# A gated cross-attention and mixture-of-experts block: the steps of the attention stages in another order

## The chip, the cores and the metric

The kernel runs on one core of a Trainium2 chip. The metric is the device time of one execution in microseconds, of which the median of several runs is given. TensorE multiplies matrices, VectorE and ScalarE do elementwise work and empty the accumulators (PSUM), GpSimd does elementwise work in SBUF, and SyncE issues the transfers from and to DRAM.

## What is computed

The input has 128 sequences of 64 tokens with 128 features, and as many context rows. Two layers follow each other, each with a cross-attention and a mixture of experts, each behind a layer norm and added to the residual with a gate:

```
x = x + tanh(g_xattn[0]) * attention0(layernorm(x), ctx)   # 16 heads of 8, rotary, causal, padding mask
x = x + tanh(g_ffn[0])   * experts0(layernorm(x))          # 64 experts, 6 of them for each token, one shared
x = x + tanh(g_xattn[1]) * attention1(layernorm(x), ctx)   # 16 heads of 8, mask by key
x = x + tanh(g_ffn[1])   * experts1(layernorm(x))          # 8 experts, 2 of them for each token
```

An attention is `softmax(mask(q k^T) * scale) v`, then the output weight and its bias, with q from the normed x, and k and v from the context. Layer 0 adds a bias to q, k and v and rotates q and k; layer 1 does neither.

## The kernel before

The 128 sequences are handled in 64 pairs of 128 rows. Each attention stage is a software pipeline over pairs, written for each engine by hand as a function `step(p)`. `p.has(k)` says whether pair p + k exists, `p.n(k)` is its number, `p.parity(k)` picks one of two buffers. `run_steps` writes the first steps and the last ones out and puts the middle into a loop of two steps at a time. Engines meet only in counting semaphores: `need(eng, s["name"], n)` makes an engine wait until the event has come n times. All instructions of an engine run in the order in which they are written, so a wait holds all that stands behind it on its engine.

In step p of the kernel before, TensorE (`attn_pe`) does, in this order:

- it waits for the key blocks of pair p (GpSimd), its mask (VectorE) and for the shifted scores of pair p - 1 (which free the accumulator);
- the projections of pair p + 2 into ps_b (L840): four in stage 0 (q and k, plain and turned for the rotation), two in stage 1;
- the scores of pair p into ps_s: the mask term (L820) and the product (L824);
- the value projection of pair p + 1 (L851);
- the turning of the heads' output of pair p - 2 (L858);
- the turnings of the normed x and of the context of pair p + 3 into ps_a (L865, L866);
- the turning of the probabilities of pair p - 1 into ps_t, eight of them (L872);
- the output product of pair p - 2 (L876);
- the product of probabilities and values of pair p - 1 (L888), 32 small ones, which wait for `probs_t`.

ScalarE (`attn_act`) copies in each step: values into blocks (L1247), in stage 1 the projections (L1253), turned heads (L1257), turned inputs (L1261) and turned probabilities (L1265, all 1024 columns in one copy); then it takes the exponential (L1269). VectorE (`attn_dve`) multiplies the projections with cosine and sine in stage 0 (`rot_terms`, L1522), takes the row maximum (L1527), norms x of pair p + 4 (L1531), subtracts the maximum (L1537), adds the output product to the residual (L1543), takes statistics (L1546), makes the mask of pair p + 1 (L1553 in stage 0, L1555 in stage 1), and divides the product by the row sums (L1563, L1567). GpSimd (`attn_pool`) adds the output bias (L629), adds up the rotation (L635, L639) and spreads the keys into blocks (L645). SyncE (`attn_stream`) issues in step p the context of pair p (L431), waits for the mask of pair p - 2, and issues in stage 0 a fill of a buffer in DRAM (L436) and the key mask (L439), in stage 1 two halves of the mask (L443).

Of the kernel before, what the change touches and what calls it, by code (L numbers as in the profile page):

```python
# [29 lines left out]
ALU = mybir.AluOpType  # L30
AX = mybir.AxisListType

P = 128
# [4 lines left out]
PAIRS = B * S // P  # L38
# [98 lines left out]
def build(nc, A, rotary, out):  # L137
# [7 lines left out]
    with stack:  # L145
# [62 lines left out]
        def area(*shape, parts=P):  # L208
# [7 lines left out]
            elif len(shape) == 4:  # L216
# [20 lines left out]
                  for i in range(2) for h in range(2)]  # L237
# [134 lines left out]
        BEFORE[1].update(small_in=160, w_turned=5, attn_ready=1, cleared=CLEARED,  # L372
                         k_blocks=2 * PAIRS, v_blocks=2 * PAIRS,
                         ctx0=8 * PAIRS, ctx1=8 * PAIRS, keep0=8 * PAIRS, keep1=8 * PAIRS)
# [44 lines left out]
        def attn_stream(eng, L, s):  # L419
            had = BEFORE[L]  # L420
            if L == 0:
                eng.wait_ge(consts, CONSTS)
            fill = sent_dram.rearrange("(n p) d -> p n d", p=P)
            per_pair = ROW_BLOCKS // PAIRS

            def step(p):
                if not p.has():
                    return

                need(eng, s["turned_in"], p.n(-1), had["turned_in"])  # L430
# [15 lines left out]
            run_steps(eng, step, 0, 4, 59, PAIRS - 1, PAIRS)  # L446

# [163 lines left out]
        def attn_pool(eng, L, s):  # L611
# [12 lines left out]
            def step(p):  # L624
                if p.has(-2):
                    need(eng, s["x_mid"], p.n(-1), had["x_mid"])
                    need(eng, s["k_blocks"], p.times(2, 2) if p.has(1) else 2 * PAIRS, had["k_blocks"])
                    row = x_res[:, bass.ds(p.n(-2), 1), :].squeeze(1)
                    g.tensor_tensor(row, row, bias_o[:], ALU.add).then_inc(s["x_new"], 1)  # L629
                if p.has(2):  # L630
# [11 lines left out]
                    need(eng, s["qk"], p.n(1), had["qk"])  # L642
                    need(eng, s["x_new"], p.n(-1), had["x_new"])
                    for b in range(2):
# [3 lines left out]
                         .then_inc(s["k_blocks"], 1)  # L648
            run_steps(eng, step, -2, 4, 59, PAIRS + 1, PAIRS)

# [155 lines left out]
        def attn_pe(eng, L, s):  # L806
# [22 lines left out]
            def step(p):  # L829
                par = p.parity()  # L830
                if p.has():
                    need(eng, s["k_blocks"], p.times(2, 1), had["k_blocks"])
                    need(eng, s["masked"], p.n(1), had["masked"])
                    need(eng, s["shifted"], p.n(), had["shifted"])
                if p.has(2):
                    need(eng, s["xc_t"], p.n(3), had["xc_t"])
                    freed = "rot_terms" if L == 0 else "qk_rot"
                    need(eng, s[freed], p.n(2), had[freed])
                    for j in range(4 if L == 0 else 2):
                        mm = t.matmul(ps_b[:, P * j:P * j + P], wqk[:, j, :], xc_t[par][:, j % 2, :],  # L840
                                      start=True, stop=True)
                    mm.then_inc(s["projected"], 1)
                if p.has():
# [23 lines left out]
                if p.has(-1):  # L867
                    need(eng, s["exp"], p.n(), had["exp"])
                    need(eng, s["probs_t"], p.n(-1), had["probs_t"])
# [21 lines left out]
            run_steps(eng, step, -3, 4, 59, PAIRS + 1, PAIRS)  # L891

# [342 lines left out]
        def attn_act(eng, L, s):  # L1235
# [4 lines left out]
            def step(p):  # L1240
                par = p.parity()
                if p.has():
                    need(eng, s["v_projected"], p.n(1), had["v_projected"])
                    need(eng, s["pv"], p.n(-1), had["pv"])
                    for j in range(2):
                        rows = slice(S * j, S * j + S)
                        a.copy(v_blocks[par][rows, :, :, HD * j:HD * j + HD], ps_c[rows, 0:P].rearrange("p (b c d) -> p c b d", b=2, c=HP))\  # L1247
                         .then_inc(s["v_blocks"], 1)
                if L == 1 and p.has(2):
                    need(eng, s["projected"], p.n(3), had["projected"])  # L1250
                    need(eng, s["qk"], p.n(1), had["qk"])
                    need(eng, s["k_blocks"], p.times(2, 1), had["k_blocks"])
                    a.copy(qk_rot[par].rearrange("p q t -> p (q t)"), ps_b[:, 0:2 * P]).then_inc(s["qk_rot"], 1)  # L1253
                if p.has(-2):
# [257 lines left out]
        def attn_dve(eng, L, s):  # L1512
            had = BEFORE[L]
            v = nc.vector
            m = sm[L]

            def step(p):
                par = p.parity()
                if L == 0 and p.has(2):
                    need(eng, s["projected"], p.n(3), had["projected"])  # L1520
                    need(eng, s["rot_sum"], p.n(2), had["rot_sum"])
                    v.tensor_tensor(rot_terms, ps_b[:].rearrange("p (a q t) -> p a q t", a=2, q=2),  # L1522
                                    cos_sin[:].rearrange("p a b s -> p a (b s)").unsqueeze(2)
                                    .to_broadcast([P, 2, 2, P]), ALU.mult).then_inc(s["rot_terms"], 1)
                if p.has():
# [8 lines left out]
                if p.has():  # L1534
                    need(eng, s["row_max"], p.n(1), had["row_max"])
                    need(eng, s["p_turned"], p.n(-1), had["p_turned"])
                    v.tensor_tensor(scores[par], ps_s[:].rearrange("p (r k) -> p r k", k=S),  # L1537
                                    row_max[par].unsqueeze(2).to_broadcast([P, HEADS, S]), ALU.subtract)\
                     .then_inc(s["shifted"], 1)
                if p.has(-2):  # L1540
                    need(eng, s["y"], p.n(-1), had["y"])
                    row = x_res[:, bass.ds(p.n(-2), 1), :].squeeze(1)
                    v.tensor_tensor(row, ps_d[:, P:2 * P], row, ALU.add).then_inc(s["x_mid"], 1)  # L1543
                if p.has(-3):
                    need(eng, s["x_new"], p.n(-2), had["x_new"])
                    v.bn_stats(stats[:, bass.ds(p.n(-3), 1), :].squeeze(1),  # L1546
                               x_res[:, bass.ds(p.n(-3), 1), :].squeeze(1)).then_inc(m["stats_done"], 1)
                if p.has(1):
# [8 lines left out]
                if p.has(-1):  # L1557
# [11 lines left out]
                     .then_inc(s["heads_out"], 1)  # L1569
            run_steps(eng, step, -4, 4, 59, PAIRS + 2, PAIRS)  # L1570

# [593 lines left out]
```

## Time and profile before

| What | Value |
|---|---|
| Median of 3 runs | 2587.29 us (2580.23 to 2593.49) |
| Profiled execution, its own time | 2598.24 us |
| Its span in the profile | 2596.5 us |
| Mean granted clock of TensorE | 0.922 of full speed |
| Busy TensorE / VectorE / GpSimd / ScalarE | 2136.0 / 1642.0 / 1117.8 / 962.3 us |
| Product with values, stage 0, first to last start | 73.20 to 510.44 us |
| Product with values, stage 1, first to last start | 1517.45 to 1923.09 us |

The product with values runs once for each pair, so the distance of its starts is the length of a step. A row of the timeline gives the start, the time and the instruction, with the number of instructions merged into it; in brackets stands how long its engine was idle before it and whose end it waited for. The chain is followed back from the last instruction to what released it.

### The profile page before, as it was taken

The page shows a single profiled execution, that of the slowest core. Times are in us where ns is not written, and L with a number is a line of the kernel's source. Part 1 is how long each engine was busy: PE and PEld are TensorE (multiplying, and loading weights), DVE is VectorE, ACT ScalarE, POOL GpSimd, SP SyncE. Part 2 cuts the span into 40 slices and gives each one's busy share as a digit, 9 for nine tenths or more (in the row PEclk, how much of TensorE's full clock was granted, in tenths as well). Part 3 has the DMA queues.
Part 4 walks back from the last instruction along what each step waited for, and adds up shares of the span by engine and source line. Part 5 has one row for each costly group of instructions (what it writes and reads, how often), then busy time and mean ns, then how long its engine had stood idle before and what let it go on. Part 6 is the DMA issues. An engine that isn't in the chain of part 4 may idle for free.

```text
span 2596.5 us, 57055 instructions
## 1 busy us (share of the span) xinstructions
PE 2136.0 (82%) x16622; PEld 1620.8 (62%) x16623; DVE 1642.0 (63%) x4656; ACT 962.3 (37%) x1862; POOL 1117.8 (43%) x1440
## 2 busy tenths in 40 slices
PE   5788888766999999999999878888873079999991
PEld 3555555555666679996666555555563067788881
DVE  5566666688788866658888755555555245544445
ACT  3344444411222224442222255555541034444440
POOL 2455555400777700007776133333321756753330
PEclk8899999967999989999999999899985589999996
DMA  8122122101655554435666520000000111111117
GB/s 193 50 58 57 55 58 57 36 1 46 177 171 168 176 146 159 163 128 167 170 175 173 161 60 20 20 20 20 20 8 7 52 55 58 61 52 45 45 44 200
DMA packets 258098, 229.31 MB, mean 88 GB/s; under 512 B 56058, under 2 KB 195268, under 8 KB 257988
## 3 DMA queue, kind: packets, MB, share of 16 engines
q1 hardware_dynamic: 236996, 184.85, 25.4%
q0 software_dynamic: 20992, 43.10, 5.4%
q8 instruction: 56, 0.92, 0.2%
q14 instruction: 54, 0.44, 0.1%
HBM read 149.04 MB, written 78.78 MB: 88 GB/s over the span
## 4 chain that ended last, share of the span: by engine, by line
PE 63%; DMA 11%; DVE 9%; issue 8%; ACT 4%; SPq 3%; POOL 2%; DVEq 1%; POOLq 0%; ACTq 0%
PE ps_c L1037 8%; DMA arena<-in_ctx_dram 5%; PE ps_b L1200 5%; PE ps_a L888 3%; PE ps_s L824 3%; ACT arena L1265 3%; PE ps_b L840 3%; PE ps_t L872 3%; PE ps_a L1194 2%; DVE arena L1537 2%; PE ps_s L1053 2%; PE ps_s L935 2%; PE ps_s L934 2%; PE ps_t L934 1%; PE ps_t L936 1%
## 5 line engine op out<-in xcount | busy, mean ns | idle before, releaser
L678 POOL DMA_INDIRECT xs_norm<-routed_results,wqk x192 | 192.2, 1001 | 338.7 <-DMA routed_results<-xs_norm 261.5
L645 POOL TENSOR_TENSOR arena<-arena,half_mask 128x512 f32<-128x512 f32 x256 | 261.5, 1043 | 45.0 <-ACT arena L1253 31.2
L667 POOL DMA_INDIRECT routed_rows<-xs_norm,wqk x192 | 198.0, 1031 | 190.2 <-DVE wqk L1743 128.2
L1037 PE MATMUL ps_c<-arena,down 128*128 128x512 f32 x528 | 269.7, 593 | 3.0 <-DVE arena L1829 2.9
L629 POOL TENSOR_TENSOR x_res<-x_res,bias_o 128x128 f32 (+1 forms) x128 | 60.1, 470 | 439.8 <-DVE x_res L1543 439.8
L1527 DVE TENSOR_REDUCE arena<-ps_s 128x16 f32<-128x1024 f32 x128 | 156.7, 1224 | 139.0 <-PE ps_s L824 139.0
L888 PE MATMUL ps_a<-arena 128*64 128x18 f32 x4096 | 144.6, 213 | 118.0 <-ACT arena L1265 118.0
L888 PEld LDWEIGHTS ps_a<-arena 128*64 128x64 f32 x4096 | 132.6, 139 | 141.7 <-ACT arena L1265 107.4
L1321 ACT ACTIVATE arena<-ps_s 128x512 f32<-128x512 f32 x176 | 105.1, 597 | 292.7 <-PE ps_t L936 287.2
L1829 DVE TENSOR_TENSOR arena<-arena,stage 128x512 f32<-128x512 f32 x256 | 175.2, 685 | 16.7 <-DMA stage<-token_weights 16.7
L2091 DVE TENSOR_TENSOR arena<-ps_t,arena 128x512 f32<-128x512 f32 x144 | 99.6, 692 | 113.4 <-ACT arena L1393 113.3
L1200 PE MATMUL ps_b<-down,arena 128*128 x1152 | 157.3, 279 | 11.2 <-DVE arena L2087 7.4
L1818 DVE TENSOR_TENSOR arena<-ps_t,arena 128x512 f32<-128x512 f32 x176 | 121.0, 688 | 70.1 <-ACT arena L1321 68.7
L714 POOL DMA_INDIRECT expert_results<-arena,target_now x144 | 141.6, 983 | 51.2 <-issue 49.0
L1537 DVE TENSOR_TENSOR arena<-ps_s,arena 128x1024 f32<-128x1024 f32 x128 | 155.8, 1217 | 0.3
L1200 PEld LDWEIGHTS ps_b<-down,arena 128*128 128x128 f32 x1152 | 139.7, 191 | 21.0 <-issue 19.4
L1265 ACT COPY arena<-ps_t 128x1024 f32<-128x1024 f32 x128 | 129.5, 1012 | 61.1 <-PE ps_t L872 61.1
L1393 ACT ACTIVATE arena<-ps_s 128x512 f32<-128x512 f32 x144 | 86.0, 597 | 169.9 <-PE ps_t L1214 169.9
L824 PE MATMUL ps_s<-arena 64*64 64x512 f32 x1024 | 145.1, 644 | 0.0
L840 PE MATMUL ps_b<-arena,wqk 128*128 128x128 f32 x768 | 124.0, 300 | 17.9 <-issue 7.2
L1269 ACT ACTIVATE arena<-arena 128x1024 f32<-128x1024 f32 x128 | 135.7, 1060 | 2.0 <-DVE arena L1537 1.8
L872 PE MATMUL ps_t<-ident,arena 128*128 128x128 f32 x1024 | 135.5, 276 | 0.0
(364 smaller groups left out, 5517.9 us busy)
## 6 DMA issues: line engine op xcount, KB each, us to landing
stage<-token_weights SPq DMA_DIRECT2D x512, 128.0 KB
routed_rows<-filler SPq DMA_DIRECT2D x64, 256.0 KB, 2.3
xs_norm<-routed_rows SPq DMA_DIRECT2D x64, 256.0 KB, 2.8
routed_results<-xs_norm SPq DMA_DIRECT2D x64, 256.0 KB, 2.0
expert_rows<-filler SPq DMA_DIRECT2D x8, 1161.0 KB, 10.6
arena<-expert_rows SPq DMA_DIRECT2D x144, 64.5 KB
arena<-in_ctx_dram SPq DMA_DIRECT2D x128, 64.0 KB, 2.3
arena<-expert_results SPq DMA_DIRECT2D x16, 512.0 KB, 5.4
```

The lines of the kernel that those rows point to most:

```text
L645: g.tensor_tensor(k_blocks[par][:, b], qk_rot[par][:, 1, S * b:S * b + S].unsqueeze(1).to_broadcast([P, HP, S]), half_mask[:].unsqueeze(2) ...
L667: eng.indirect_dma_start(sent_dram, bass.IndirectOffsetOnAxis(ap=row_of[:, n, k:k + 1], axis=0), xs_norm[:, n, :], None).then_inc(m["sent" ...
L678: eng.indirect_dma_start(xs_norm[:, TOP0 * r + k, :], None, back_dram, bass.IndirectOffsetOnAxis(ap=row_of[:, n, k:k + 1], axis=0))\
L824: mm = t.matmul(dst(h, b), qk_rot[par][rows, 0, S * b:S * b + S], k_blocks[par][rows, b].rearrange("p g k -> p (g k)"), start=False, stop= ...
L840: mm = t.matmul(ps_b[:, P * j:P * j + P], wqk[:, j, :], xc_t[par][:, j % 2, :], start=True, stop=True)
L872: mm = t.transpose(ps_t[:, P * c:P * c + P], flat[:, P * c:P * c + P], ident[:])
L888: mm = t.matmul(ps_a[rows, V_COLS * c:V_COLS * c + V_COLS], probs_t[:, c, rows], v_blocks[q][:, c, b, :], start=True, stop=True)
L1037: t_.matmul(y_ps[:], down[:, c, :], hidden[c % HBUFS], start=(c == 0), stop=(c == C - 1))\
L1200: mm = t_.matmul(ps_b[:, 0:P], b_hidden_t[j.parity(-3)][:, P * c:P * c + P], down[:, bass.ds(first_down + c, 1), :].squeeze(1), start=(c = ...
L1265: a.copy(probs_t.rearrange("p a b -> p (a b)"), ps_t[:]).then_inc(s["probs_t"], 1)
L1537: v.tensor_tensor(scores[par], ps_s[:].rearrange("p (r k) -> p r k", k=S), row_max[par].unsqueeze(2).to_broadcast([P, HEADS, S]), ALU.subt ...
L1829: v.tensor_tensor(hidden[c % HBUFS], gated[k], wide_weight[g % WBUFS], ALU.mult)\
```

## The change

The change gives the attention step another order, in both stages.

- TensorE: the output product stands first, for pair p - 3 instead of p - 2; then come scores, value projection and turnings; the projections of pair p + 2 stand between the turned probabilities and the product with values. The turnings of the probabilities signal twice, after four and after eight. The product waits for each half of the copy apart.
- ScalarE: the copy of the turned probabilities is two copies of 512 columns. In stage 1 the copy of the projections stands behind them, ahead of the exponential.
- VectorE: the addition of the output product (pair p - 3) is the first of a step; `rot_terms` stands behind the subtraction; the statistics are for pair p - 4.
- GpSimd: the bias is added for pair p - 3.
- SyncE: the context of pair p + 1 is issued in step p, ahead of the wait for the mask of pair p - 2.

```diff
 attn_stream:
             def step(p):
+                if p.has(1):
+                    q = p.parity(1)
+                    need(eng, s["turned_in"], p.n(), had["turned_in"])
+                    eng.dma_start(ctx_in[q], ctx_dram[bass.ds(p.times(P, 1), P), :]).then_inc(s[f"ctx{q}"], 16)
                 if not p.has():
                     return
-
-                need(eng, s["turned_in"], p.n(-1), had["turned_in"])
-                eng.dma_start(ctx_in[p.parity()], ctx_dram[bass.ds(p.times(P), P), :])\
-                   .then_inc(s[f"ctx{p.parity()}"], 16)
                 need(eng, s["masked"], p.n(-1), had["masked"])
...
 attn_pool:
-                if p.has(-2):
-                    need(eng, s["x_mid"], p.n(-1), had["x_mid"])
+                if p.has(-3):
+                    need(eng, s["x_mid"], p.n(-2), had["x_mid"])
...
 attn_pe:
-                if p.has(2):
-                    need(eng, s["xc_t"], p.n(3), had["xc_t"])
...
-                    mm.then_inc(s["projected"], 1)
+                if p.has(-3):
+                    need(eng, s["heads_t"], p.n(-2), had["heads_t"])
+                    t.matmul(ps_d[:, P:2 * P], heads_t, wo[:], start=True, stop=True).then_inc(s["y"], 1)
                 if p.has():
                     scores_of(par)
...
                     for c in range(HP):
                         mm = t.transpose(ps_t[:, P * c:P * c + P], flat[:, P * c:P * c + P], ident[:])
-                    mm.then_inc(s["p_turned"], 1)
-                if p.has(-2):
-                    need(eng, s["heads_t"], p.n(-1), had["heads_t"])
-                    t.matmul(ps_d[:, P:2 * P], heads_t, wo[:], start=True, stop=True).then_inc(s["y"], 1)
+                        if c % 4 == 3:
+                            mm.then_inc(s["p_turned"], 1)
+                if p.has(2):
+                    need(eng, s["xc_t"], p.n(3), had["xc_t"])
+                    freed = "rot_terms" if L == 0 else "qk_rot"
+                    need(eng, s[freed], p.n(2), had[freed])
+                    for j in range(4 if L == 0 else 2):
+                        mm = t.matmul(ps_b[:, P * j:P * j + P], wqk[:, j, :], xc_t[par][:, j % 2, :],
+                                      start=True, stop=True)
+                    mm.then_inc(s["projected"], 1)
                 if p.has(-1):
                     q = p.parity(-1)
-                    need(eng, s["probs_t"], p.n(), had["probs_t"])
...
                     for c in range(HP):
+                        if c % 4 == 0:
+                            need(eng, s["probs_t"], p.times(2, -1, c // 4 + 1), had["probs_t"])
...
 attn_act:
-                if L == 1 and p.has(2):
...
-                    a.copy(qk_rot[par].rearrange("p q t -> p (q t)"), ps_b[:, 0:2 * P]).then_inc(s["qk_rot"], 1)
...
                 if p.has(-1):
-                    need(eng, s["p_turned"], p.n(), had["p_turned"])
                     need(eng, s["pv"], p.n(-1), had["pv"])
-                    a.copy(probs_t.rearrange("p a b -> p (a b)"), ps_t[:]).then_inc(s["probs_t"], 1)
+                    for half in range(2):
+                        need(eng, s["p_turned"], p.times(2, -1, half + 1), had["p_turned"])
+                        a.copy(probs_t[:, 4 * half:4 * half + 4].rearrange("p a b -> p (a b)"),
+                               ps_t[:, 512 * half:512 * half + 512]).then_inc(s["probs_t"], 1)
+                if L == 1 and p.has(2):
...
+                    a.copy(qk_rot[par].rearrange("p q t -> p (q t)"), ps_b[:, 0:2 * P]).then_inc(s["qk_rot"], 1)
                 if p.has():
                     need(eng, s["shifted"], p.n(1), had["shifted"])
...
 attn_dve:
-                if L == 0 and p.has(2):
...
+                if p.has(-3):
+                    need(eng, s["y"], p.n(-2), had["y"])
+                    row = x_res[:, bass.ds(p.n(-3), 1), :].squeeze(1)
+                    v.tensor_tensor(row, ps_d[:, P:2 * P], row, ALU.add).then_inc(s["x_mid"], 1)
...
-                if p.has(-2):
-                    need(eng, s["y"], p.n(-1), had["y"])
...
-                if p.has(-3):
-                    need(eng, s["x_new"], p.n(-2), had["x_new"])
...
+                if L == 0 and p.has(2):
+                    need(eng, s["projected"], p.n(3), had["projected"])
+                    need(eng, s["rot_sum"], p.n(2), had["rot_sum"])
+                    v.tensor_tensor(rot_terms, ps_b[:].rearrange("p (a q t) -> p a q t", a=2, q=2),
...
+                if p.has(-4):
+                    need(eng, s["x_new"], p.n(-3), had["x_new"])
...
```

## Rows read from the trace of the kernel before

**Rows 1.** The page's chain that ended last, by line, shares of the span.

```profile
PE ps_c L1037 8%; DMA arena<-in_ctx_dram 5%; PE ps_b L1200 5%; PE ps_a L888 3%; PE ps_s L824 3%; ACT arena L1265 3%; PE ps_b L840 3%; PE ps_t L872 3%; PE ps_a L1194 2%; DVE arena L1537 2%; PE ps_s L1053 2%; PE ps_s L935 2%; PE ps_s L934 2%; PE ps_t L934 1%; PE ps_t L936 1%
```

**Rows 2.** Windows: length, busy PE, PEld, DVE, ACT, POOL, clock, DMA share, GB/s.

```profile
300.00:400.00 100.00, 81.50 (x1035) 59.27 (x1035) 65.25 (x129) 44.62 (x87) 55.61 (x71) 0.98 0.20 55
1700.00:1800.00 100.00, 82.05 (x1047) 58.18 (x1047) 57.54 (x123) 53.37 (x108) 37.57 (x45) 0.95 0.08 20
```

**Rows 3.** Timeline: first and last product of 64, stage 0, then stage 1.

```profile
73.20 1.11 PE L888 MATMUL ps_a<-arena 128*64 128x18 f32 x32 [1.10 <-ACT arena L1265]
...
510.44 1.70 PE L888 MATMUL ps_a<-arena 128*64 128x18 f32 x32 [0.88 <-ACT arena L1265]
...
1517.45 1.77 PE L888 MATMUL ps_a<-arena 128*64 128x18 f32 x32 [1.10 <-ACT arena L1265]
...
1923.09 1.11 PE L888 MATMUL ps_a<-arena 128*64 128x18 f32 x32 [0.88 <-ACT arena L1265]
```

**Rows 4.** Timeline of one step of stage 1, TensorE, VectorE and ScalarE.

```profile
1703.86 0.52 PEld L840 LDWEIGHTS ps_b<-arena,wqk 128*128 128x128 f32 x4 [0.22 <-issue]
...
1704.50 0.41 PE L820 MATMUL ps_s<-masked,spread 64*64 64x512 bf16 x4
...
1705.70 0.45 PE L851 MATMUL ps_c<-wv,arena 128*64 128x64 f32 x8
1705.85 1.22 DVE L1527 TENSOR_REDUCE arena<-ps_s 128x16 f32<-128x1024 f32 x1 [1.48 <-PE ps_s L824]
...
1706.46 1.04 PE L872 MATMUL ps_t<-ident,arena 128*128 128x128 f32 x8
...
1706.73 0.37 ACT L1261 COPY arena<-ps_a 128x256 f32<-128x256 f32 x1
...
1707.24 1.22 DVE L1537 TENSOR_TENSOR arena<-ps_s,arena 128x1024 f32<-128x1024 f32 x1
1707.34 0.39 PE L876 MATMUL ps_d<-wo,arena 128*128 128x128 f32 x2
1707.54 1.01 ACT L1265 COPY arena<-ps_t 128x1024 f32<-128x1024 f32 x1 [0.43 <-PE ps_t L872]
1708.37 0.28 DVE L1543 TENSOR_TENSOR x_res<-ps_d,x_res 128x128 f32 x1
1708.49 1.06 ACT L1269 ACTIVATE arena<-arena 128x1024 f32<-128x1024 f32 x1
...
1708.77 0.21 DVE L1555 TENSOR_SCALAR masked<-arena 128x128 bf16<-128x128 int32 x1
1708.79 1.11 PE L888 MATMUL ps_a<-arena 128*64 128x18 f32 x32 [1.07 <-ACT arena L1265]
...
1709.83 0.71 PE L840 MATMUL ps_b<-arena,wqk 128*128 128x128 f32 x4
```

**Rows 5.** The chain in order of time, stage 0: mask, and context behind it.

```profile
296.13 0.28 DVE masked L1553
...
298.18 2.47 DMA arena<-in_ctx_dram
```

**Rows 6.** Timeline of stage 0: projections, start of the scores, rotation terms.

```profile
311.05 1.16 PE L840 MATMUL ps_b<-arena,wqk 128*128 128x128 f32 x8
...
312.14 0.41 PE L820 MATMUL ps_s<-masked,spread 64*64 64x512 bf16 x4
...
312.25 0.69 DVE L1522 TENSOR_TENSOR arena<-ps_b,cos_sin 128x512 f32<-128x512 f32 x1 [0.50 <-PE ps_b L840]
```

**Rows 7.** Timeline of an early step of stage 0 where TensorE waits for a mask.

```profile
66.17 0.28 DVE L1553 SCALAR_TENSOR_TENSOR masked<-arena,future 128x128 bf16<-128x128 int32 x1
...
66.55 1.66 PE L840 MATMUL ps_b<-arena,wqk 128*128 128x128 f32 x8 [2.55 <-DVE masked L1553]
```

**Rows 8.** The chain in order of time, early in stage 0.

```profile
92.54 2.01 PE ps_b L840 x8
```

**Rows 9.** Window of two microseconds in stage 1, columns as in the windows above.

```profile
1652.00:1654.00 2.00, 2.00 (x17) 1.55 (x14) 1.53 (x3) 0.67 (x3) 0.00 (x0) 0.50 0.00 0
```

More of the change, by code:

```diff
@@ L372, in build @@
         BEFORE[1].update(small_in=160, w_turned=5, attn_ready=1, cleared=CLEARED,
-                         k_blocks=2 * PAIRS, v_blocks=2 * PAIRS,
+                         k_blocks=2 * PAIRS, v_blocks=2 * PAIRS, p_turned=2 * PAIRS, probs_t=2 * PAIRS,
                          ctx0=8 * PAIRS, ctx1=8 * PAIRS, keep0=8 * PAIRS, keep1=8 * PAIRS)
@@ L445, in step @@
                            .then_inc(keep, 16)
-            run_steps(eng, step, 0, 4, 59, PAIRS - 1, PAIRS)
+            run_steps(eng, step, -1, 4, 59, PAIRS - 1, PAIRS)
         def stage_jobs(L):
@@ L642, in step @@
                     need(eng, s["qk"], p.n(1), had["qk"])
-                    need(eng, s["x_new"], p.n(-1), had["x_new"])
+                    need(eng, s["x_new"], p.n(-2), had["x_new"])
                     for b in range(2):
@@ L648, in step @@
                          .then_inc(s["k_blocks"], 1)
-            run_steps(eng, step, -2, 4, 59, PAIRS + 1, PAIRS)
+            run_steps(eng, step, -2, 4, 59, PAIRS + 2, PAIRS)
         def dense_pool(eng, m):
@@ L834, in step @@
                     need(eng, s["shifted"], p.n(), had["shifted"])
-                if p.has(2):
-                    need(eng, s["xc_t"], p.n(3), had["xc_t"])
[L837 to L841, printed above, removed]
-                    mm.then_inc(s["projected"], 1)
+                if p.has(-3):
+                    need(eng, s["heads_t"], p.n(-2), had["heads_t"])
+                    t.matmul(ps_d[:, P:2 * P], heads_t, wo[:], start=True, stop=True).then_inc(s["y"], 1)
                 if p.has():
@@ L868, in step @@
                     need(eng, s["exp"], p.n(), had["exp"])
-                    need(eng, s["probs_t"], p.n(-1), had["probs_t"])
+                    need(eng, s["probs_t"], p.times(2, -1), had["probs_t"])
                     flat = scores[p.parity(-1)].rearrange("p r k -> p (r k)")
@@ L890, in step @@
                     mm.then_inc(s["pv"], 1)
-            run_steps(eng, step, -3, 4, 59, PAIRS + 1, PAIRS)
+            run_steps(eng, step, -3, 4, 59, PAIRS + 2, PAIRS)
         def moe_pe_setup(eng, L, m):
@@ L1262, in step @@
                 if p.has(-1):
-                    need(eng, s["p_turned"], p.n(), had["p_turned"])
                     need(eng, s["pv"], p.n(-1), had["pv"])
-                    a.copy(probs_t.rearrange("p a b -> p (a b)"), ps_t[:]).then_inc(s["probs_t"], 1)
+                    for half in range(2):
[4 more added lines that the diff above has]
+                    need(eng, s["projected"], p.n(3), had["projected"])
+                    need(eng, s["qk"], p.n(1), had["qk"])
+                    need(eng, s["k_blocks"], p.times(2, 1), had["k_blocks"])
+                    a.copy(qk_rot[par].rearrange("p q t -> p (q t)"), ps_b[:, 0:2 * P]).then_inc(s["qk_rot"], 1)
                 if p.has():
@@ L1518, in step @@
                 par = p.parity()
-                if L == 0 and p.has(2):
[L1520 to L1524, printed above, removed]
+                if p.has(-3):
+                    need(eng, s["y"], p.n(-2), had["y"])
+                    row = x_res[:, bass.ds(p.n(-3), 1), :].squeeze(1)
+                    v.tensor_tensor(row, ps_d[:, P:2 * P], row, ALU.add).then_inc(s["x_mid"], 1)
                 if p.has():
@@ L1535, in step @@
                     need(eng, s["row_max"], p.n(1), had["row_max"])
-                    need(eng, s["p_turned"], p.n(-1), had["p_turned"])
+                    need(eng, s["p_turned"], p.times(2, -1), had["p_turned"])
                     v.tensor_tensor(scores[par], ps_s[:].rearrange("p (r k) -> p r k", k=S),
@@ L1539, in step @@
                      .then_inc(s["shifted"], 1)
-                if p.has(-2):
-                    need(eng, s["y"], p.n(-1), had["y"])
-                    row = x_res[:, bass.ds(p.n(-2), 1), :].squeeze(1)
-                    v.tensor_tensor(row, ps_d[:, P:2 * P], row, ALU.add).then_inc(s["x_mid"], 1)
-                if p.has(-3):
-                    need(eng, s["x_new"], p.n(-2), had["x_new"])
-                    v.bn_stats(stats[:, bass.ds(p.n(-3), 1), :].squeeze(1),
-                               x_res[:, bass.ds(p.n(-3), 1), :].squeeze(1)).then_inc(m["stats_done"], 1)
+                if L == 0 and p.has(2):
+                    need(eng, s["projected"], p.n(3), had["projected"])
+                    need(eng, s["rot_sum"], p.n(2), had["rot_sum"])
+                    v.tensor_tensor(rot_terms, ps_b[:].rearrange("p (a q t) -> p a q t", a=2, q=2),
+                                    cos_sin[:].rearrange("p a b s -> p a (b s)").unsqueeze(2)
+                                    .to_broadcast([P, 2, 2, P]), ALU.mult).then_inc(s["rot_terms"], 1)
+                if p.has(-4):
+                    need(eng, s["x_new"], p.n(-3), had["x_new"])
+                    v.bn_stats(stats[:, bass.ds(p.n(-4), 1), :].squeeze(1),
+                               x_res[:, bass.ds(p.n(-4), 1), :].squeeze(1)).then_inc(m["stats_done"], 1)
                 if p.has(1):
@@ L1569, in step @@
                      .then_inc(s["heads_out"], 1)
-            run_steps(eng, step, -4, 4, 59, PAIRS + 2, PAIRS)
+            run_steps(eng, step, -4, 4, 59, PAIRS + 3, PAIRS)
         def dense_dve(eng, m):
```

4 lines of the change are left out of this document (removed).

## The prediction

> **What bounds the kernel now.** I read the page's chain first, then the windows, then single steps. The chain of the whole span [rows 1] holds 5% of transfers of the context rows, on a core whose transfers have room: about 130 us in which nothing else was late. The windows by 100 us [rows 2] place it: both attention stages keep TensorE only 82% busy. In these windows VectorE is busy 65 and 58%, GpSimd 56 and 38%, so no engine is full, and the order of the step is the limit. I measure the step by the product with values, L888, which runs once per pair: from first to last [rows 3] stage 0 takes 437.24 us for 63 steps, 6.94 us each, stage 1 405.64 us, 6.44 each.
>
> One step of stage 1 [rows 4], from one projection (L840) to the next, lasts 5.97 us without a transfer wait. TensorE's work in it, from start to start: projections 0.64, scores 1.20 (L820 to L851), value projection and turnings 0.76 (L851 to L872), eight turnings of probabilities 0.88, product with values 1.04. The output product L876 has two passes; at 0.14 to 0.16 a pass, as the projections cost (1.09/8 [rows 6] and 0.64/4), it takes 0.3. Sum 4.82. The other 1.15 us lie between L876 and L888: TensorE waits there for the one copy L1265, which starts only after all eight turnings.
>
> The second wait is the context's [rows 5]. SyncE issues it behind its wait for the mask; from the mask's end (296.41) to the landing (300.65) pass 4.24 us, and the turning L865 waits for it. This closes a loop through the step, which accounts for most of the rest of the 6.94 and 6.44.
>
> **The change, part by part.** I count from the start of the scores, t = 0.
>
> *Copy in halves, projections in front of the product.* Turnings start at 1.96 (1.20 + 0.76) and the copy started 1.08 after them [rows 4]; after four of eight it can start at 1.96 + 1.08 - 0.44 = 2.60, just when the copy of the inputs (L1261: 2.23 to 2.60) is over. A copy of 512 columns is not in the trace: above 0.37 (256 columns) and below 1.01 (1024); on the line between them it takes 0.58, so two take 1.17, 0.16 more than one. They end at 3.18 and 3.77. The projections now fill 2.84 to 3.48 in stage 1 and to 3.93 in stage 0 (1.09, [rows 6]); the product's second half begins 0.52 later, at 4.00 or 4.45. Both halves are there: the 1.15 us go. The cover in stage 1 is 0.23; without it the price is what is missing of it.
> ScalarE's busy time is 53% of stage 1 [rows 2], and the rows above charge 0.16 for the second copy, off TensorE's path. Against splitting speaks the Trainium skill, Perfetto Trace Analysis, section Optimizing Scalar/DVE Operations: each ScalarE instruction carries a fixed access cost (about 51 ns on PSUM, twice that as profiled), so fewer, larger ones are better where the engine is saturated. By that figure the sum would be the same, at most 0.1 on ScalarE for each step; the trace agrees that there is such a fixed part, 0.16.
>
> *Queue behind on ScalarE.* Stage 1's copy of the projections (256 columns, 0.37 as L1261) now stands between the halves and the exponential: 3.77 to 4.14. The exponential, whose subtraction L1537 ends at 2.74 + 1.22 = 3.96, runs 4.14 to 5.20 instead of 3.96 to 5.02. The two value copies behind it, at most 0.37 each, end by 5.94; the next value projection wants them at 6.10. So 0.18 is absorbed, with 0.16 left.
>
> *Output product moved to the head of the next step.* The same two passes, 0.3. They now stand behind the step's wait for key blocks, mask and shifted scores, but nobody is in a hurry: VectorE adds them at about 0.7 after, well ahead of its maximum, which waits for the scores (1.35). GpSimd's bias addition and the statistics move back a step, the same instructions. Bound: zero, or 0.3 once per stage at the end, where the last output product has no cover; I take 0.3 each.
>
> *Context one step earlier.* SyncE's order within a round stays fill, mask, context; what changes is which context. The one issued behind the mask of step p is now turned in step p + 2 rather than p + 1. It lands at most 4.24 after the mask (5.12 in stage 0, below), at 9.4, and is wanted at 2 x 5.5 + 1.6 = 12.6: 3.2 us of cover. In stage 1 the mask ends at 4.28; with stage 0's 4.24 as a bound it lands at 8.5 and is wanted at 11.4. This wait goes wholly.
>
> *What is late next.* VectorE [rows 4]: maximum 1.35, subtraction 2.74, its next instruction 3.87, and two short ones 0.20 apart. Stage 1: statistics 3.87, mask 4.07 to 4.28; TensorE goes on 0.10 after a mask [rows 7], at 4.38. Its product ends at 3.48 + 1.04 = 4.52, so TensorE itself is the limit: 4.82, and 0.22 of branch in every other step (the idle time before the first weight load of L840, [rows 4]), 0.1 a step: **4.9**.
> Stage 0: the rotation terms L1522 now stand in front of the mask and wait for the projections, whose result they take 1.20 after these start [rows 6]: 2.84 + 1.20 = 4.04. They last 0.69, of which 0.09 overlaps, as with the subtraction (1.22 long, next at 1.13): statistics 4.64, mask 4.84, its end 5.12 (0.28, [rows 7]), TensorE on at 5.22, while its product ended at 4.97. So a new wait of 0.25 arises, and the step is 5.22 + 0.3 = **5.5** (bounds: 5.27 without the wait; 5.9 if each of VectorE's handoffs costs 0.1 more). The branch hides in it. GpSimd needs 55.61% of 6.94 = 3.9 us a step [rows 2], so it fits, and its key blocks have a whole step of slack.
>
> *Sum.* Stage 0: 437.2 - 63 x 5.52 = 89.4. Stage 1: 405.6 - 63 x 4.9 = 96.9. Not kept: the first steps of stage 0 run at half clock (projections 2.01 instead of 1.09, [rows 8]); two such steps cost about 0.84 x 5.3 x 2 = 9 more than I charged. The last three steps of each stage have no projections, some 5 us less in all; ends +0.6. Gain 186.3 - 9 + 5 - 0.6 = 181 us. The profiled execution took 2598.2 us (span 2596.5), so 2417 for it; it stood 11 us above the median of the three runs, 2587.3, and I predict that: **2406 us**.
>
> **Rivals.**
> *Longer handoffs.* VectorE's chain to the mask costs 0.1 more at each of four places than the best rows show, and TensorE waits for it in both stages: 5.9 and 4.38 + 0.4 + 0.3 + 0.1 = 5.2. Gain 63 x (1.04 + 1.24) - 5 = 139: about 2448 us. For it: stage 1 has only 0.14 to spare, and ScalarE 0.16. Against it: the handoffs are measured, not supposed.
> *The context stays late, and the kernel gets slower.* If the transfer that follows a mask were still wanted one step later, the new late mask would close the old loop: 5.12 + 4.24 - 1.58 = 7.8 us in stage 0 and 4.28 + 4.24 - 1.58 = 6.9 in stage 1: 63 x (0.84 + 0.5) = 84 us slower, 2671 us. It turns the sign where the landing is over 3.4 us behind the mask (6.94 + 1.58 - 5.12); with two steps of lead it stalls only from 7.5 us on, and the rows show 4.24. For it: SyncE's queue remains in order behind the mask. Against it: the diff issues the next pair's context ahead of that wait.
> *The clock.* In stage 1 the granted clock falls to 0.50 (1.2 GHz) for whole stretches [rows 9], after steps with gaps, and the stage stands at 0.95 [rows 2]. A stage that ran wholly at the lower level would have steps of 5.27 x 2.01/1.09 = 9.7 us; the gain of stage 0 is lost when 34% of it does ((6.94 - 5.52)/(9.7 - 5.52)). At today's 0.95, a tenth of the time at half speed, both steps are some 5% longer: about 30 us, 2436 us. Against it: the change takes gaps away. The Trainium skill, TensorE: Matmul & The Clock Gate, section HAM oscillation, tells of the same: waits for data put a busy loop back to the slow clock; by that rule, the trace agrees, fewer waits leave less of the slow level.
>
> **Chances and range.** Forecast 64%, its own range 2380 to 2430. Longer handoffs 20%, clock 10%, late context 4%, a loss by some stretch at half clock 2%. The range 2375 to 2460 takes in the first three but for their ends, about 8 in 10. A change under 0.5% (13 us) can't be told from none here, as the three runs before differ by 13. Faster 0.93, same 0.02, slower 0.05.
>
> **What would show it.** Between L888's starts 5.5 and 4.9 us; no wait of L865 for the context; no wait of the product for ScalarE's copy; a wait of some 0.25 at the step's head in stage 0, ended by the mask, and none in stage 1; halves of 0.58; granted clock 1.00 in both stages; expert stages as before. It is wrong if the product still waits for the second half, if value copies delay the value projection in stage 1, if the mask's wait is much over 0.25, or if the time lost in the steps moves to GpSimd's key blocks.

## The result and the profile after

The changed kernel takes 2469.62 us (median of 9 runs, 2458.11 to 2474.44) against 2587.84 us before (10 runs): the ratio is 0.9538, 95% interval 0.9519 to 0.9557. It is faster by 118 us where 181 were forecast, and lies 10 us above the range. The profiled execution took 2467.61 us, its span is 2465.8 us.

The first view of the changed kernel is the timeline, with the first and the last product with values of each stage (L890, before L888), as in [rows 3].

```profile
66.58 1.11 PE L890 MATMUL ps_a<-arena 128*64 128x18 f32 x32
...
481.63 1.11 PE L890 MATMUL ps_a<-arena 128*64 128x18 f32 x32 [0.39 <-ACT arena L1263]
...
1487.07 1.11 PE L890 MATMUL ps_a<-arena 128*64 128x18 f32 x32
...
1794.14 1.11 PE L890 MATMUL ps_a<-arena 128*64 128x18 f32 x32 [0.39 <-ACT arena L1263]
```

Stage 1 takes 307.07 us for 63 steps, 4.87 each: forecast 4.9. Stage 0 takes 415.05 us, 6.59 each: forecast 5.5. Of the 130.7 us between the two spans, stage 1 gave 98.6, stage 0 only 22.2, the stretch before the first product 6.6 (73.20 to 66.58), and the rest 3.3. So the whole miss lies in stage 0. The windows of the changed kernel, which answer to [rows 2], show there what was not forecast:

```profile
300.00:400.00 100.00, 90.00 (x1088) 66.98 (x1087) 71.77 (x133) 46.84 (x104) 58.74 (x74) 0.88 0.23 58
1700.00:1800.00 100.00, 93.39 (x1327) 69.28 (x1323) 73.80 (x162) 65.68 (x151) 45.21 (x57) 0.99 0.09 22
```

The granted clock of stage 0 fell from 0.98 to 0.88, though TensorE is busy more of the time than before; that of stage 1 rose from 0.95 to 0.99 (this window reaches past its end; from 1500 to 1600 and from 1650 to 1750 us it is 1.00). The chain of the changed kernel has lost the context transfers of [rows 1]; its places are taken by TensorE's own lines:

```profile
PE ps_c L1039 8%; PE ps_b L1202 5%; PE ps_s L824 5%; PE ps_a L890 4%; PE ps_t L867 4%; PE ps_a L1196 3%; PE ps_d L837 2%; PE ps_b L875 2%; PE ps_s L820 2%; DMA stage<-token_weights 2%; PE ps_c L846 2%; PE ps_s L1055 2%; PE ps_s L937 1%; PE ps_s L936 1%; PE ps_t L938 1%
```

The timeline of stage 0 shows where a step is lost. Two steps follow each other here; L837 is the output product at a step's head.

```profile
301.42 0.28 DVE L1557 SCALAR_TENSOR_TENSOR masked<-arena,future 128x128 bf16<-128x128 int32 x1
301.46 0.82 POOL L635 TENSOR_TENSOR arena<-arena 128x256 f32<-128x256 f32 x1 [3.55 <-DVE arena L1545]
...
301.80 0.46 PE L837 MATMUL ps_d<-wo,arena 128*128 128x128 f32 x2 [0.27 <-issue]
302.19 0.41 PE L820 MATMUL ps_s<-masked,spread 64*64 64x512 bf16 x4
...
303.30 2.05 POOL L645 TENSOR_TENSOR arena<-arena,half_mask 128x512 f32<-128x512 f32 x2
...
304.68 0.76 DVE L1533 TENSOR_SCALAR arena<-x_res,mean,rstd 128x128 f32 x1
...
305.03 1.06 PE L875 MATMUL ps_b<-arena,wqk 128*128 128x128 f32 x8
...
307.24 0.72 POOL L635 TENSOR_TENSOR arena<-arena 128x256 f32<-128x256 f32 x1 [1.25 <-DVE arena L1545]
307.29 0.83 DVE L1557 SCALAR_TENSOR_TENSOR masked<-arena,future 128x128 bf16<-128x128 int32 x1
...
308.25 0.48 PE L837 MATMUL ps_d<-wo,arena 128*128 128x128 f32 x2 [1.12 <-DVE masked L1557]
...
308.66 0.41 PE L820 MATMUL ps_s<-masked,spread 64*64 64x512 bf16 x4
308.90 1.59 PE L824 MATMUL ps_s<-arena 64*64 64x512 f32 x8
...
313.06 1.06 PE L875 MATMUL ps_b<-arena,wqk 128*128 128x128 f32 x8
...
315.82 0.41 PE L820 MATMUL ps_s<-masked,spread 64*64 64x512 bf16 x4
```

In the first step the mask starts at 301.42, just ahead of GpSimd's addition L635, takes 0.28 us, and TensorE waits 0.27, close to the forecast 0.25. The row puts the wait down to issue, but TensorE goes on 0.10 after the mask's end, as in [rows 7]. In the next one L635 starts first (307.24); the mask starts 0.05 later, takes 0.83 and ends 0.16 after L635. The norm of x before it (L1533) took 0.76 instead of 0.34 beside the key blocks L645, and ended 0.09 after them. TensorE waits 1.12 us, and right behind that wait its scores take 1.59 instead of 1.03: from 309 to 313 us the granted clock is 0.57, from 302.5 to 306 it was 1.00. Between the starts of the product with values the steps last 5.59 and 8.04, in turn. From 100 to 400 us the mask takes 272 ns at best, 550 in the mean and 830 at worst. All of its 22 long ones begin while L635 runs and end 0.15 us after it, and the 22 norms held by L645 end 0.08 after L645.

In stage 1 the step runs nearly as forecast; timeline of the changed kernel:

```profile
1642.80 1.07 ACT L1263 COPY arena<-ps_t 128x512 f32<-128x512 f32 x2
...
1643.04 0.61 PE L875 MATMUL ps_b<-arena,wqk 128*128 128x128 f32 x4
...
1643.58 1.11 PE L890 MATMUL ps_a<-arena 128*64 128x18 f32 x32
...
1644.27 0.21 DVE L1559 TENSOR_SCALAR masked<-arena 128x128 bf16<-128x128 int32 x1
...
1644.75 0.48 PE L837 MATMUL ps_d<-wo,arena 128*128 128x128 f32 x2
1645.17 0.41 PE L820 MATMUL ps_s<-masked,spread 64*64 64x512 bf16 x4
```

The two halves of the copy take 1.07 together (forecast 1.17), the projections cover them, and the product starts with no idle time ahead of it.

### The profile page after: what moved, and what is told of

Read it like the earlier page. It is cut to its first block, busy times and chain, and to the rows that moved or that the text cites. A ratio compares the mean times of both kernels' runs of the same rounds, so it can differ in the third digit from the quotient of the medians.

```text
span 2465.8 us, 57669 instructions
## 1 busy us (share of the span) xinstructions
PE 2116.8 (86%) x16622; PEld 1621.5 (66%) x16623; DVE 1660.4 (67%) x4656; ACT 960.0 (39%) x1990; POOL 1119.4 (45%) x1440
## 4 chain that ended last, share of the span: by engine, by line
PE 72%; DVE 10%; DMA 7%; issue 6%; POOL 2%; ACT 1%; SPq 1%; DVEq 1%; POOLq 0%; ACTq 0%
PE ps_c L1039 8%; PE ps_b L1202 5%; PE ps_s L824 5%; PE ps_a L890 4%; PE ps_t L867 4%; PE ps_a L1196 3%; PE ps_d L837 2%; PE ps_b L875 2%; PE ps_s L820 2%; DMA stage<-token_weights 2%; PE ps_c L846 2%; PE ps_s L1055 2%; PE ps_s L937 1%; PE ps_s L936 1%; PE ps_t L938 1%
## 5 line engine op out<-in xcount | busy, mean ns | idle before, releaser
L645 POOL TENSOR_TENSOR arena<-arena,half_mask 128x512 f32<-128x512 f32 x256 | 261.5, 1042 | 172.0 <-ACT arena L1269 166.9
L890 PE MATMUL ps_a<-arena 128*64 128x18 f32 x4096 | 142.5, 212 | 2.3 <-ACT arena L1263 2.3
L867 PE MATMUL ps_t<-ident,arena 128*128 128x128 f32 x1024 | 143.8, 287 | 0.0
L1263 ACT COPY arena<-ps_t 128x512 f32<-128x512 f32 x256 | 138.0, 588 | 13.0 <-PE ps_t L867 10.0
L890 PEld LDWEIGHTS ps_a<-arena 128*64 128x64 f32 x4096 | 130.0, 138 | 18.3 <-issue 3.6
L635 POOL TENSOR_TENSOR arena<-arena 128x256 f32<-128x256 f32 x64 | 48.9, 764 | 186.9 <-DVE arena L1545 186.9
L1254 ACT COPY arena<-ps_d 128x128 f32<-128x128 f32 x128 | 33.9, 265 | 254.9 <-PE ps_d L853 254.9
```

What stands on the lines that cost most here:

```text
L645: g.tensor_tensor(k_blocks[par][:, b], qk_rot[par][:, 1, S * b:S * b + S].unsqueeze(1).to_broadcast([P, HP, S]), half_mask[:].unsqueeze(2) ...
```

## Experiments

Two questions were open: what makes stage 0 late, and whether the other parts of the forecast are right or only add up. Three theories stood for the first. **Hold** ("port" in the expectations): mask and norm on VectorE are held by an instruction of GpSimd that began earlier, and the lower clock follows from TensorE's wait. **Chain:** VectorE's chain is too long by its handoffs, and GpSimd has no part in it. **Clock:** a fuller TensorE gets the lower clock by itself.

### The mask first

```diff
 attn_dve:
+                if L == 0 and p.has(1):
+                    mask_next()
                 if L == 0 and p.has(2):
                     need(eng, s["projected"], p.n(3), had["projected"])
...
-                if p.has(1):
+                if L == 1 and p.has(1):
...
```

> The changed kernel, with the mask of stage 0 moved ahead of the rotation terms on VectorE. Theory (port): the mask took 0.83 instead of 0.27 us where GpSimd's first addition (L635), which the rotation terms release, was already running; TensorE's wait of 1.1 us for it then brings the lower clock. With the mask first GpSimd is idle: mask 0.27 in every step, no wait of TensorE for it, granted clock near 1.00, steps of stage 0 at 5.3 to 5.5 instead of 6.59, about 2390 to 2402 us. Rival (clock): the lower clock comes in stage 0 by itself as TensorE is fuller; it stays at 0.87 and the time falls by 63 x 0.3 at most, to about 2450. Rival (chain): VectorE's chain is too long in any order, GpSimd has no part: the rotation terms are late instead, about 2460.

2391.42 us, ratio 0.9252 [0.9215, 0.9289]; 5.36 us a step in stage 0 (67.91 to 405.88), 4.87 in stage 1. Window of stage 0, and two masks and a norm of this kernel:

```profile
300.00:400.00 100.00, 99.30 (x1358) 74.95 (x1360) 86.12 (x167) 60.10 (x130) 73.50 (x94) 1.00 0.25 67
```

```profile
301.32 0.28 DVE L1547 SCALAR_TENSOR_TENSOR masked<-arena,future 128x128 bf16<-128x128 int32 x1
...
305.42 0.98 DVE L1533 TENSOR_SCALAR arena<-x_res,mean,rstd 128x128 f32 x1
...
307.46 0.28 DVE L1547 SCALAR_TENSOR_TENSOR masked<-arena,future 128x128 bf16<-128x128 int32 x1
```

The mask is 0.28 in both steps, TensorE is 99% busy at clock 1.00 and waits no more. The norm is still held (0.98), but with the mask that early it costs no more than 0.1 us a step (5.27 where it is moved as well, below). Chain and clock both expected some 2450 us or more; neither holds for this wait.

### GpSimd waits for the mask

```diff
 attn_pool:
                         need(eng, s["rot_terms"], p.n(3), had["rot_terms"])
+                        need(eng, s["masked"], p.n(2), had["masked"])
                         need(eng, s["qk_rot"], p.n(2), had["qk_rot"])
```

> The changed kernel in which GpSimd's first addition of stage 0 (L635) waits for the mask of the step too; VectorE's order stays. Port: the mask takes 0.27 in each step, as nothing of GpSimd runs beside it, TensorE's wait falls to the forecast 0.25 to 0.35, steps of 5.5 to 5.7, about 2405 to 2420 us; the norm of x may still be held by the key blocks. Chain: a wait added on GpSimd can gain nothing, 2470 or slower. Clock: 2450 to 2470, clock still 0.87.

2424.22 us, ratio 0.9374 [0.9338, 0.9409]; 5.91 us a step in stage 0, clock 1.00. A wait added to GpSimd made the kernel 45 us faster than the changed one, and of the three theories only the hold expects that: VectorE's order is the same. The size came out 0.2 us a step above what was expected, and the timeline says why:

```profile
305.39 2.05 POOL L646 TENSOR_TENSOR arena<-arena,half_mask 128x512 f32<-128x512 f32 x2
306.54 0.98 DVE L1534 TENSOR_SCALAR arena<-x_res,mean,rstd 128x128 f32 x1
...
309.37 0.27 DVE L1558 SCALAR_TENSOR_TENSOR masked<-arena,future 128x128 bf16<-128x128 int32 x1
309.78 0.48 PE L838 MATMUL ps_d<-wo,arena 128*128 128x128 f32 x2 [0.79 <-DVE masked L1558]
```

The mask is free now, but the norm is held by the key blocks in each step until they end (305.39 + 2.05 = 307.44; the norm ends at 307.52), and that shifts all behind it.

### TensorE kept busy in its wait

```diff
 attn_pe:
                     mm.then_inc(s["pv"], 1)
+                    if L == 0 and p.has(1):
+                        for _ in range(3):
+                            t.matmul(ps_t[:, 0:P], ident[:], wo[:], start=True, stop=True)
```

> The changed kernel with three products more behind the product with values in each step of stage 0, into an accumulator that is free then; their result is not used. They keep TensorE busy for some 0.8 us of its wait for the mask, and the mask stays as late as it is. Port with the clock as a consequence of the gap: the granted clock goes to 1.00, the bad steps lose their 1.5 us at the lower level, the good ones pay some 0.5 us: about 2435 to 2445 us. Clock by itself (a fuller TensorE is slowed): the clock stays or falls, and the time rises to 2490 or more.

2424.93 us, ratio 0.9378 [0.9343, 0.9413]; 5.96 us a step in stage 0 at clock 1.00. That is 10 us below what was expected. The holds are still there (masks of 554 ns in the mean from 100 to 400 us, 550 in the changed kernel), and added work made the kernel 45 us faster. So the lower clock comes from the wait, not from fullness. Of the 1.22 us a step between the changed kernel (6.59) and the one with the mask first (5.36) some 0.6 go with the clock; the fill costs time of its own, so this share is a lower bound.

### Mask first, and the norm in VectorE's idle time

```diff
 attn_dve (beside the mask first):
+                if p.has(4):
+                    need(eng, s["turned_in"], p.n(3), had["turned_in"])
+                    v.tensor_scalar(x_norm[par], ...
                 if p.has():
                     need(eng, s["qk"], p.n(1), had["qk"])
                     v.tensor_reduce(row_max[par], ...
```

> The first run with, in both stages, the norm of x ahead of the row maximum as well, in VectorE's wait for the scores. Port: the norm is no more held (0.76 instead of 0.34) between maximum and subtraction, where it lies on the path; stage 0 comes to TensorE's own 5.3 us, stage 1 stays at 4.87 as TensorE is full there: 2385 to 2395 us, 0 to 10 below the first run. Chain: no less than the first run.

2387.52 us, ratio 0.9234 [0.92, 0.9268], in range; its interval overlaps that of the first run. In the profile stage 0 is at 5.27 us a step, the figure of TensorE's own sum in the prediction (in the middle of the stage 5.28 and 5.40 in turn; the shorter last steps pull the mean down), stage 1 at 4.89. In every second step of stage 0 the norm is still held (0.86 to 0.88 us beside L639), but now where VectorE would wait for the scores. The kernel's median is the lowest of all versions, not clearly below that of the first run.

### The parts by themselves

The kernel before with SyncE's part alone, the diff of `attn_stream` as shown in the change:

> The kernel before with SyncE's part of the change alone: context of pair p + 1 issued in step p, ahead of the wait for the mask. Forecast: the wait of the turning for the context goes, the wait of the product for the copy stays: stage 0 at 6.3 (6.65 in the step shown, less 0.36 of transfer wait) instead of 6.94, stage 1 at 5.97 instead of 6.44, about 2518 us, up to 2530 where gaps leave the clock low. Rival: the transfer was hidden behind the copy's wait anyway, 2575 or more.

2532.06 us, ratio 0.9791 [0.9752, 0.9829]; steps of 6.26 and 5.97 us, as forecast; the time is 2 us above the 2530 allowed for. No wait for the context is left, that for the copy is: for TensorE the waits between 150 and 350 us read (us in total, times, longest)

```profile
PE ps_a L888 <- ACT arena L1265: 27.2, 31, 0.9
```

that is 0.88 us in each of 31 steps. By the steps the context is worth 63 x (0.68 + 0.47) = 72 us; the time measured, 55 us by the medians, is less, as this profiled execution (2520.31 us) was the fastest of its four, 12 us below their median, and that of the kernel before stood 11 above its own.

The changed kernel with SyncE's part undone:

> The changed kernel with SyncE's part undone: the context of pair p in step p, behind the mask before it. Forecast, as in the rival on record: the late mask closes the old loop, about 7.8 us a step in stage 0 and 6.9 at most in stage 1, so 2600 to 2675 us, slower than the kernel before. Rival: the context has room anyway, 2470.

2649.31 us, ratio 1.0226 [1.018, 1.0271]: slower than the kernel before. Stage 0 takes 8.50 us a step (68.56 to 604.04; 7.8 forecast), stage 1 5.65 (6.9 was a bound), so the two misses offset each other in the time. The 7.8 counted on a free mask and the full clock; here masks take 562 ns in the mean from 100 to 400 us and the granted clock is 0.83 to 0.88. Without this part the others lose more in stage 0 than they bring in stage 1. The wait for the context between 150 and 350 us:

```profile
PE ps_a L860 <- DMA arena<-in_ctx_dram: 40.2, 22, 2.5
```

The changed kernel with one copy of 1024 columns, one signal and one wait:

> The changed kernel with the turned probabilities copied in one piece of 1024 columns again, one signal and one wait. Forecast: the copy ends at 4.09 behind the start of the scores, stage 1's product could start at 3.48: 0.6 us of wait a step, stage 1 at 5.5. In stage 0 the product starts at 3.93 and the late mask hides the rest: unchanged at 6.6, or changed by the phase of the bad steps. About 2508 us. Rival: the projections alone cover the copy in both stages, 2470.

2489.26 us, ratio 0.9623 [0.9587, 0.9659]. Stage 1 pays 0.8 us a step, somewhat more than the 0.6 expected (5.67; the product waits 0.75 to 0.80 for the copy). Stage 0 gets faster, 5.98 instead of 6.59, at clock 1.00: a copy that comes later makes the product wait 0.35 us, which leaves less to wait for the mask (0.58 in every second step), and the clock stays up. The masks are held as before (552 ns in the mean). In stage 0, as the order stood, the split of the copy cost 0.6 us a step.

The changed kernel with the projections and rotation terms of stage 0 back at the front:

> The changed kernel with the projections of stage 0 back at the front of the step (ahead of the output product) and the rotation terms at the front of VectorE's; stage 1 as changed. Port: GpSimd's additions are released a whole step part earlier, so the mask is free of them (0.27), but the norm may be held by the key blocks; the product waits 0.45 for the second half again, and the projections wait for the mask: 5.9 to 6.3 a step, 2425 to 2450 us. If the move of the projections is the gain of stage 0, it gets slower than 6.6: over 2470.

2480.68 us, ratio 0.9586 [0.9551, 0.962]; 6.72 us a step in stage 0. The forecast (5.9 to 6.3) was wrong, and the other reading, that the step gets slower than 6.6, has the right figure: with the move stage 0 is 0.13 us a step faster. But the mask is not free of GpSimd here, as the forecast had it: the key blocks run beside it.

```profile
308.14 2.04 POOL L645 TENSOR_TENSOR arena<-arena,half_mask 128x512 f32<-128x512 f32 x2
...
309.40 0.93 DVE L1565 SCALAR_TENSOR_TENSOR masked<-arena,future 128x128 bf16<-128x128 int32 x1
...
310.44 1.13 PE L840 MATMUL ps_b<-arena,wqk 128*128 128x128 f32 x8 [1.24 <-DVE masked L1565]
```

The mask ends 0.15 after the key blocks and takes 930 ns in the mean. TensorE waits 1.1 to 1.2 us in every step, and yet the clock is 1.00. This asked for a test of what a wait does to the clock.

### Waits without GpSimd

The kernel with the mask first, and ahead of the mask on VectorE two row maxima whose result is not used, in every second step of stage 0, or in every step:

```diff
 attn_dve:
+                if L == 0 and p.has(1) and p.parity() == 0 and p.has():
+                    v.tensor_reduce(scratch[:, 0:16], ps_s[:].rearrange("p (r k) -> p r k", k=S), AX.X, ALU.max)
+                    v.tensor_reduce(scratch[:, 16:26], ps_s[:, 0:640].rearrange("p (r k) -> p r k", k=S), AX.X, ALU.max)
                 if L == 0 and p.has(1):
                     mask_next()
```

> The first run (mask first, 5.36 us a step, clock 1.00) with 1.8 us of extra row maxima from the accumulator ahead of the mask on VectorE in every second step of stage 0; their result is not used. They make TensorE wait some 1.1 us for the mask in every second step, as in the changed kernel, with no part of GpSimd in it. If such a wait is what brings the lower clock: clock 0.87 in stage 0 and 6.5 to 6.7 us a step, about 2465 to 2475 us. If the wait alone does not (the hold by GpSimd or its phase is needed): clock 1.00 and 5.36 + 0.55 = 5.9 a step, about 2426 us.

> The same extra row maxima in every step of stage 0. If a wait of 1.1 us brings the lower clock wherever it stands: clock 0.87 or less, 7.2 us a step or more, 2505 us or more. If waits in every step leave the clock alone, as in the run with the projections in front, where TensorE waits 1.1 to 1.2 us in every step at 1.00: 5.36 + 1.1 = 6.45 a step, about 2460 us.

In every second step: 2481.93 us, ratio 0.9537 [0.9503, 0.957], clock 0.87 to 0.88, 6.72 us a step. In every step: 2491.85 us, ratio 0.9567 [0.9532, 0.9602], clock 0.98, 6.72 us a step as well. One window of each, in this order:

```profile
300.00:400.00 100.00, 89.87 (x1082) 64.07 (x1079) 81.07 (x148) 47.33 (x105) 59.00 (x75) 0.88 0.23 59
```

```profile
300.00:400.00 100.00, 80.60 (x1076) 60.19 (x1078) 93.34 (x162) 47.72 (x104) 57.50 (x74) 0.98 0.21 56
```

The mask is free in both (273 to 284 ns), so the wait comes from the added maxima. A wait of this size in every second step (1.39 us in the trace, where 1.1 was meant) brings the lower clock with no held mask in it; the time is 7 us above the expected range. In every step (1.53 and 0.98 us in turn) it hardly does; 6.72 a step lies between the two expectations, 6.45 and 7.2. Little more than half the waiting costs the same time.

## Why the prediction was wrong

- **Stage 1 was right in its path**, and its sum by some luck: forecast 4.9 us a step, measured 4.87. No wait for copy or context is left, and the exponential and value copies fit behind the inserted copy of the projections. But two terms missed and cancel: the output product takes 0.42 (1644.75 to 1645.17) for 0.3, the projections 0.54 (1643.04 to 1643.58) for 0.64. The second copy costs 0.06 (1.07 for the 1.01 of one copy), where 0.16 was charged.
- **The context's part was right** in mechanism: alone it takes the steps to 6.26 and 5.97, the latter being the step without a transfer wait of the prediction; undone it closes the old loop, as the rival had it, and the kernel gets slower than before (8.50 us a step in stage 0 for 7.8, 5.65 in stage 1 for at most 6.9).
- **The step that failed is "What is late next" for stage 0**: mask at 4.84 with its end at 5.12 (0.28), and the subtraction at 2.74, which counts the norm ahead of it at 0.34, "so a new wait of 0.25 arises". The place was right, the mask behind the rotation terms is what is late; the durations were not. They were taken from steps in which GpSimd held neither. In the changed order the rotation terms release L635 just as the mask wants to start, and the norm falls on the key blocks; each is held until GpSimd's instruction ends. That GpSimd "fits" by its 3.9 us a step was true and said nothing about when it runs. The mask first, or GpSimd kept waiting, takes the hold of the mask away and the time with it.
- **What it cost** can be read from the two steps shown, each from the start of its scores (L820), against the forecast 5.52. The first lasts 6.47 (302.19 to 308.66): 0.84 of the excess is the late mask, 0.55 by its own hold and some 0.26 by that of the norm. The second lasts 7.16 (to 315.82): its projections (L875) start 4.40 after the scores instead of 2.84, so 1.56 is the lower clock, and its wait is the forecast one. In each, 0.1 is the output product. The sum for stage 0 had no term for the clock, and in these two steps it is the largest part of the miss.
- **The rival "Longer handoffs" named the right place** but the wrong cause, and with 0.1 us at each of four places less than the 0.42 and 0.55 us of the two holds. It also had stage 1 at 5.2.
- **The clock was wrong in direction for stage 0.** "The change takes gaps away" was true, and the clock fell from 0.98 to 0.88 all the same; the gaps left are long in every second step only (1.12 and 0.27 us), and added waits in every second step bring the same clock. The prediction's conclusion from the Trainium skill (TensorE: Matmul & The Clock Gate, HAM oscillation), that fewer waits leave less of the slow level, is contradicted by the trace here: TensorE is busy 90% for 81.5%, at a lower clock. [rows 2] gave no sign of it either: both stages keep TensorE 82% busy, at 0.98 and 0.95.
- **The half copies** are worth their price in stage 1 (0.8 us a step) and cost 0.6 in stage 0 as the order stood. That the projections cover them was forecast well.

The trace of the kernel before held the warning. Early in stage 0 its timeline has a mask that starts 0.05 after L635, as in the changed order, and takes 0.83 us, with TensorE waiting 1.24 for it; some steps later it has one of 1.00 us beside the key blocks, which end at 73.93, 0.16 before it:

```profile
57.71 0.72 POOL L635 TENSOR_TENSOR arena<-arena 128x256 f32<-128x256 f32 x1
...
57.76 0.83 DVE L1553 SCALAR_TENSOR_TENSOR masked<-arena,future 128x128 bf16<-128x128 int32 x1
...
58.68 2.04 PE L840 MATMUL ps_b<-arena,wqk 128*128 128x128 f32 x8 [1.24 <-DVE masked L1553]
...
71.83 2.10 POOL L645 TENSOR_TENSOR arena<-arena,half_mask 128x512 f32<-128x512 f32 x2
...
73.09 1.00 DVE L1553 SCALAR_TENSOR_TENSOR masked<-arena,future 128x128 bf16<-128x128 int32 x1
```

The Trainium skill, SBUF — State Buffer, section Who interferes with whom, states the rule: VectorE and GpSimd share one pair of ports; a VectorE instruction in a two-port mode, which a tensor_scalar can enter, needs it, and so does one with two inputs in SBUF beside a GpSimd instruction that reads SBUF; the second to start waits for the whole of the first. The traces agree: the norm (a tensor_scalar) and the mask (two inputs in SBUF) end 0.08 to 0.16 us after GpSimd's instruction when they start behind it, and the maximum, the subtraction and the rotation terms, which take one input from PSUM, keep 1.22, 1.21 and 0.67 to 0.69 us throughout. Whether the norm ran in a two-port mode no row shows.

What stays open: why a long wait in every second step brings the lower clock and waits in every step hardly do. How the 1.22 us a step divides between waiting and clock is read from single steps only, as each run that removes the one also moves the other.

## What to carry to other kernels

When an instruction of VectorE is moved, look at what GpSimd runs at its new place: two engines with spare time can still meet in each step, and the spread of one instruction's duration (272 to 830 ns here) shows it before the mean does. Order work so that what another engine waits for comes ahead of what releases GpSimd. A transfer bound to a late signal should be moved first of all; without that part this change was a loss (ratio 1.0226).

## What the runs showed of the hardware that was not expected

- TensorE's granted clock was 1.00 with waits of 1.1 to 1.2 us in every step of 6.7 us (79% busy), and 0.86 to 0.88 with a wait of 1.1 us in every second step (90% busy). Three products of fill in each step brought it back to 1.00 and gained 45 us.
- An instruction of VectorE that GpSimd holds ends at a fixed time after GpSimd's instruction, wherever in it it began. From 100 to 400 us, held masks end 0.15 us after it, begun 0.04 us into it in the changed kernel and 0.26 with the projections in front; held norms end 0.08 after it, begun 0.05 to 0.58 into it, over all runs. With the projections in front a norm that begins 0.03 us ahead of L639 is held too (0.84 us), while in the changed kernel a mask 0.04 ahead of L635 is not (0.28).
- Some edits that add work or waits made the kernel faster: fill on TensorE, a wait on GpSimd (45 us each), and in stage 0 the longer copy in one piece (0.6 us a step).
